# Graph attention layers: query and sum loads move from SyncE to ScalarE, exponentials also in PSUM, another order at the end of a layer

## The diff under test

SyncE keeps only the row fetches; the loads of query windows (`q_win`) and of summed nodes (`nsum`) go to ScalarE's queue. ScalarE reads the first targets of seven windows once a pass, instead of one for each group. The exponentials of a group are taken twice, once into PSUM (`score_ps`) and once into `msg`; VectorE makes the messages of a group from the PSUM copy in one product instead of three, and builds the next one-hot before the clip instead of after it. The last group of a layer is worked with the 3 tiles that it has (`LAST_TILES`) and not with 8; in the last pass the second norm is done by the end of the second group, and after the last group the first norm of the last nodes goes ahead of the second norm of the nodes before them.

```diff
-PIECES = ((0, 3), (3, 6), (6, 8))
+FIRSTS = 8
...
+        score_ps = iota_bank[:, P:P + 2 * TILES * H].rearrange("p (s t h) -> p s t h", s=2, h=H)
...
# SyncE
-                        load_pass(l, 0, j, first_round=True)
+                        fetch_pass(l, 0, j, first_round=True)
...
-                    load_pass(l, ROUNDS, 0, fetch=False)
-                    load_nsum(l, LAST, (l + 1) * GROUPS, QUAD)
...
# TensorE, after the last pass
-                            sum_group(RING - 1, (l + 1) * GROUPS - 1)
+                            sum_group(RING - 1, (l + 1) * GROUPS - 1, LAST_TILES)
+                            turn_h1(b, PAIR)
+                            pe.wait_ge(h1_t_ready, done(b))
+                            turn_attn(m, w)
+                            project_hidden(l, b, PAIR)
+                            project_attn(l, m, m - 2, w)
+                            project_ffn(l, b, PAIR)
+                            return
...
# ScalarE
-                nc.scalar.activation(msg[:, s % 2, :, D:SW], clip[:].rearrange("p (t h) -> p t h", h=H), ACT.Exp,
-                                     scale=DH ** -0.5).then_inc(score_ready, 1)
+                act.wait_ge(msg_ready, done(n - 2))
+                scores = clip[:, 0:tiles * H].rearrange("p (t h) -> p t h", h=H)
+                nc.scalar.activation(score_ps[:, s % 2, 0:tiles], scores, ACT.Exp, scale=DH ** -0.5).then_inc(score_ready, 1)
+                nc.scalar.activation(msg[:, s % 2, 0:tiles, D:SW], scores, ACT.Exp, scale=DH ** -0.5).then_inc(score_kept, 1)
...
+            def load_window(l, first, s, n):
+
+                act.wait_ge(query_spread, done(n - 2))
+                act.dma_start(q_win[:, s % 2, :], q_table[l][bass.ds(first, WIN), :]).then_inc(q_win_loaded[s % 2], 16)
...
-                                copy_onehot_t(s + 1, n + 1)
-                                if fetch:
+                                copy_onehot_t(s + 1, n + 1, following)
+                                if not (last and s >= 2):
+                                    load_window(l, firsts[s + 3], s, n + 2)
+                                if first and s == 0:
+                                    load_nsum(l, i - LAG, l * GROUPS + 4 * i - 2)
+                                if not last:
                                     fetch_rows(l, t, RING * j + s)
-                                exp_scores(s, n)
...
# VectorE
+                last = v.tensor_tensor(msg[:, s % 2, 0:mine, 0:D].rearrange("p t (h d) -> p t h d", h=H),
+                                       kv[:, s, 0:mine, D:2 * D].rearrange("p t (h d) -> p t h d", h=H),
+                                       score_ps[:, s % 2, 0:mine].unsqueeze(3).to_broadcast([P, mine, H, DH]), ALU.mult)
...
+            SECOND_NORM_BY_END = {1: (0, 0, 0, 1, 3, 6, 10, 22)}
+            FIRST_NORM_BY_END = {3: (22,) * 8}
...
                         if not edges:
                             if first:
                                 divide_sums(m, w)
-                            if second:
+                                first_norm(l, i - LAG, m, w, range(5 + RSQRT_STEPS))
+                                second_norm(l, i - LAG - 1, b, wb, range(1), kept)
+                                first_norm(l, i - LAG, m, w, range(5 + RSQRT_STEPS, NORM_STEPS))
+                                second_norm(l, i - LAG - 1, b, wb, range(1, NORM_STEPS), kept)
```

More of the change, by code:

```diff
@@ L218, in gnn @@
         g_dup = sb("g_dup", [P, 4])
-        g_bc = sb("g_bc", [P, P])
-        g_same = sb("g_same", [P, P])
-        g_tmp = sb("g_tmp", [P, P])
+        flat_onehot_f = onehot_f[:].rearrange("p s t c -> p (s t c)")
+        g_bc, g_same, g_tmp = (flat_onehot_f[:, k * P:(k + 1) * P] for k in range(3))
         g_msg = sb("g_msg", [P, SW])
@@ L453, in _, with fetch_pass, load_nsum @@
             zero_sums(0)
[L455 to L468, removed]
-                for s in range(RING):
[L470 to L473, removed]
-                    if fetch:
[L475 to L480, removed]
+            def fetch_pass(l, t, j, first_round=False, last_round=False):
+                for s in range(RING):
+                    fetch_rows(l, t, j, s, first_round, last_round)
+            def load_nsum(l, j, w=PAIR):
                 sp.wait_ge(attn_ready, done(l * ITEMS + j - 1))
@@ L676, in project_edges, with spread_query @@
                 last.then_inc(edge_projected, 1)
-            def spread_query(l, i, s, n):
+            def spread_query(l, i, s, n, tiles=TILES):
                 pe.wait_ge(onehot_t_ready, done(n))
@@ L681, in spread_query, with sum_group @@
                 pe.wait_ge(query_used, done(n - 1))
-                for t in range(TILES):
+                for t in range(tiles):
                     last = pe.matmul(q_bank[:, t, :], onehot_t[:, s % 2, t, :], q_win[:, s % 2, :], start=True, stop=True)
                 last.then_inc(query_spread, 1)
-            def sum_group(s, n):
+            def sum_group(s, n, tiles=TILES):
                 pe.wait_ge(carry_onehot_built, done(n))
@@ L690, in sum_group @@
                 pe.wait_ge(onehot_widened, done(n))
+                pe.wait_ge(score_kept, done(n))
                 pe.wait_ge(msg_ready, done(n))
-                for t in range(TILES):
+                for t in range(tiles):
                     last = pe.matmul(acc, onehot_f[:, s % 2, t, :], msg[:, s % 2, t, :],
-                                     start=False, stop=(t == TILES - 1))
+                                     start=False, stop=(t == tiles - 1))
                 last.then_inc(group_summed, 1)
@@ L772, in one_pass @@
                             if edges:
-                                spread_query(l, i, s, n)
-                                turn_onehot(s + 1, n + 1)
+                                here, following = (LAST_TILES if last_pass and k == RING - 1 else TILES for k in (s, s + 1))
+                                spread_query(l, i, s, n, here)
+                                turn_onehot(s + 1, n + 1, following)
                                 if not (last_pass and s == RING - 1):
-                                    project_edges(l, i + (s + 1) // RING, (s + 1) % RING, n + 1)
+                                    project_edges(l, i + (s + 1) // RING, (s + 1) % RING, n + 1, following)
                             if second and s == 0:
@@ L782, in one_pass @@
                                 turn_attn(m, w)
-                            if second and s == 3 and l + 1 < L:
+                            if not edges and not first and s == 1 and l + 1 < L:
+                                turn_h2(b - 1, PAIR)
+                                project_kvq(l, b - 1, b, PAIR)
+                            if second and (edges or not first) and s == 3 and l + 1 < L:
                                 turn_h2(b, wb)
@@ L830, in _ @@
         def _(act):
-            for done_by_act in (onehot_t_ready, score_ready, onehot_widened, carry_ready, attn_t_ready, h1_t_ready,
+            for done_by_act in (onehot_t_ready, score_ready, score_kept, onehot_widened, carry_ready, attn_t_ready, h1_t_ready,
                                 relu_ready, h2_t_ready, kvq_staged, c_squared, c_h_t_ready, c_kvq_ready,
@@ L870, in store_out, with store_item, copy_onehot_t @@
                 act.dma_start(out[:, bass.ds(j * PAIR, w), :], x_all[:, bass.ds(j * PAIR, w), :]).then_inc(out_stored, 16)
-            def copy_onehot_t(s, n):
+            def store_item(l, j, m, w):
+                if l + 1 < L:
+                    store_kvq(l, j, m, w)
+                else:
+                    store_out(j, m, w)
+            def copy_onehot_t(s, n, tiles=TILES):
                 act.wait_ge(onehot_turned, done(n))
-                nc.scalar.copy(onehot_t[:, s % 2], t_bank[:]).then_inc(onehot_t_ready, 1)
@@ L883, in widen_onehot, with load_firsts @@
+            def widen_onehot(s, n, tiles=TILES):
                 act.wait_ge(onehot_built, done(n))
                 act.wait_ge(group_summed, done(n - 2))
-                nc.scalar.copy(onehot_f[:, s % 2], onehot[:, s % RING]).then_inc(onehot_widened, 1)
-            def write_sums(l, g, s, n, first_write=False):
+                nc.scalar.copy(onehot_f[:, s % 2, 0:tiles], onehot[:, s % RING, 0:tiles]).then_inc(onehot_widened, 1)
+            def load_firsts(i):
+                _, firsts = nc.values_load_multi_w_load_instructions(
+                    firsts_all[0:1, bass.ds(i * FIRSTS, FIRSTS - 1)], engines=[mybir.EngineType.Activation],
+                    min_val=0, max_val=NP_ - 1,
+                    skip_runtime_bounds_check_because="a group's first target is a node, so below N")
+                return firsts
@@ L889, in write_sums @@
+            def write_sums(l, first, s, n, first_write=False):
                 act.wait_ge(group_summed, done(n))
                 nc.scalar.copy(carry[:, s % 2, :], acc).then_inc(carry_ready, 1)
-                _, (first,) = nc.values_load_multi_w_load_instructions(
```

(96 more changed lines are left out.)

102 lines of the change are left out of this document (55 added, 47 removed).

## What the kernel has to compute

```python
def exphormer_layer(h, edge_attr, src, dst, p):
    Qh, Kh, Vh = ((h @ w).reshape(n, H, DH) for w in (wq, wk, wv))
    Eh = (edge_attr @ we).reshape(-1, H, DH)
    s = jnp.sum(Kh[src] * Qh[dst] * Eh, axis=-1, keepdims=True) / np.sqrt(DH)
    score = jnp.exp(jnp.clip(s, -5.0, 5.0))
    msg = Vh[src] * score
    wV = jax.ops.segment_sum(msg, dst, num_segments=n)
    Z = jax.ops.segment_sum(score, dst, num_segments=n)
    h_attn = (wV / (Z + 1e-06)).reshape(n, D)
    h1 = layer_norm(h + (h_attn @ wo + bo), g1, be1)
    ffn = jax.nn.relu(h1 @ w1 + b1) @ w2 + b2
    return layer_norm(h1 + ffn, g2, be2)
```

## The kernel as it stood

| what | value |
|---|---|
| time, median of 3 runs | 4025.0 us (4019.87 to 4026.68) |
| profiled execution: time / span | 4025.55 us / 4023.7 us |
| GpSimd busy, idle before its gathers | 2901.3 us (72%), 1060.1 us |
| TensorE matmuls busy | 3066.2 us (76%) |
| VectorE busy | 2471.6 us (61%) |
| ScalarE busy (without issuing DMAs) | 1005.1 us (25%) |
| granted TensorE clock, mean | 0.715 |

### One profiled run, no edit

The page is one execution under the profiler, slowest core; times in us unless marked ns, Lnnn a source line. Parts: engine busy times, 40 slices in busy tenths (PEclk is TensorE's granted clock), DMA queues, the critical chain, the costliest instruction groups (busy, mean ns, idle before and its releaser), DMA issues.

```text
span 4023.7 us, 96402 instructions
## 1 busy us (share of the span) xinstructions
PE 3066.2 (76%) x21566; PEld 2929.8 (73%) x21566; DVE 2471.6 (61%) x8703; ACT 1005.1 (25%) x2034; POOL 2901.3 (72%) x3060
## 2 busy tenths in 40 slices
PE   6777777777788877777867787787878777787886
PEld 5776776777777767767857676777768777777775
DVE  5466666656566666666744666666665656666666
ACT  4222222222222222222312222222222222222222
POOL 2777777777777777777747777777777777777773
PEclk8777777777777677777756767667676777767677
DMA  7334333333333333333323333333333333333332
GB/s 217 88 91 123 93 86 95 89 91 89 92 91 91 89 95 88 92 93 93 96 53 87 89 90 89 87 91 86 89 91 85 91 85 91 88 88 87 91 88 63
DMA packets 341925, 371.54 MB, mean 92 GB/s; under 512 B 198273, under 2 KB 240386, under 8 KB 341346
## 3 DMA queue, kind: packets, MB, share of 16 engines
q0 software_dynamic: 97472, 199.82, 18.9%
q10 hardware_dynamic: 132288, 126.30, 11.4%
q1 hardware_dynamic: 111714, 41.55, 4.1%
HBM read 329.27 MB, written 38.07 MB: 91 GB/s over the span
## 4 chain that ended last, share of the span: by engine, by line
SPq 73%; issue 18%; PE 4%; DVE 3%; DMA 1%; ACT 0%; ACTq 0%; DVEq 0%
SPq L419 51%; SPq L409 16%; SPq L463 4%; SPq L458 1%; PE q_bank L683 1%; SPq L482 1%; PE e_bank L674 1%; PE acc_bank L693 1%; DMA q_win<-q_table 0%; PE t_bank L667 0%; SPq L462 0%; DMA sums<-carry 0%; PE e_bank L712 0%; PE hid_bank L635 0%; DMA q_table<-msg 0%
## 5 line engine op out<-in xcount | busy, mean ns | idle before, releaser
L559 POOL DMA_INDIRECT kv<-kv_table,src_slot x3046 | 2896.9, 951 | 1060.1 <-issue 1051.7
L683 PE MATMUL q_bank<-q_win,onehot_t 80*128 80x64 f32 x6272 | 1108.8, 351 | 650.0 <-issue 382.6
L683 PEld LDWEIGHTS q_bank<-q_win,onehot_t 80*128 80x128 f32 x6272 | 1052.7, 262 | 722.2 <-issue 621.4
L674 PE MATMUL e_bank<-we_sb,attr 128*128 128x128 f32 x3136 | 710.4, 399 | 139.9 <-DVE prod L1316 125.4
L674 PEld LDWEIGHTS e_bank<-we_sb,attr 128*128 128x128 f32 x3136 | 635.2, 299 | 154.7 <-issue 153.7
L874 ACT CAST onehot_t<-t_bank 80x1024 f32<-80x1024 bf16 x393 | 396.2, 1008 | 1368.7 <-PE t_bank L667 1311.5
L693 PE MATMUL acc_bank<-msg,onehot_f 128*80 128x68 f32 x6272 | 659.8, 273 | 0.8 <-ACT onehot_f L885 0.8
L1328 DVE TENSOR_TENSOR prod<-prod,q_bank 128x512 f32<-128x512 f32 x392 | 269.5, 687 | 628.6 <-PE q_bank L683 624.1
L693 PEld LDWEIGHTS acc_bank<-msg,onehot_f 128*80 128x80 f32 x6272 | 635.5, 191 | 1.0 <-ACT onehot_f L885 1.0
L1351 DVE TENSOR_TENSOR msg<-kv,msg 128x192 f32<-128x192 f32 (+2 forms) x1176 | 319.7, 327 | 261.8 <-ACT msg L879 261.2
L1316 DVE TENSOR_TENSOR prod<-kv,e_bank 128x512 f32<-128x512 f32 (+1 forms) x392 | 262.7, 670 | 295.0 <-DMA kv<-kv_table,src_slot 232.5
(11 more groups left out here) (133 smaller groups left out, 2148.4 us busy)
## 6 DMA issues: line engine op xcount, KB each, us to landing
sp_kv<-kv_table SPq DMA_DIRECT2D x8192, 0.5 KB
attr<-in_edge_attr_t ACTq DMA_DIRECT2D x396, 256.0 KB
kv<-kv_table,src_slot POOLq DMA_INDIRECT x3046
act_kv<-kv_table ACTq DMA_DIRECT2D x2048, 0.5 KB
sums<-carry ACTq DMA_DIRECT2D x392, 21.2 KB
q_win<-q_table SPq DMA_DIRECT2D x392, 20.0 KB
sums<-zeros SPq DMA_DIRECT2D x8, 850.0 KB, 6.9
nsum<-sums SPq DMA_DIRECT2D x94, 68.0 KB
```

The source lines that it names most:

```text
L559: nc.gpsimd.indirect_dma_start(out=kv[:, s, t, :], out_offset=None, in_=kv_table[l][:, :], in_offset=bass.IndirectOffsetOnAxis(ap=src_slot ...
L674: last = pe.matmul(e_bank[:, t::TILES // 2, :], attr[:, s, t * P:(t + 1) * P], we_sb[:, l, :], start=True, stop=True)
L683: last = pe.matmul(q_bank[:, t, :], onehot_t[:, s % 2, t, :], q_win[:, s % 2, :], start=True, stop=True)
```

## A guess before measuring

GpSimd's gathers were taken to bound the layers, with no gather running at the two layer ends. From 4025 us, 25 us inside the layers and 14 us at the ends were subtracted: 3986 us, range 3960 to 4018 us.

## Measured

The kernel now needs 1.4% less time.

The changed kernel took 3967.29 us (median of 4 runs, 3964.67 to 3968.65) beside 4025.84 us of the kernel before on the same chip: a ratio of 0.9856 (95% interval 0.9839 to 0.9873), 58 us less. The prediction was 3986 us, with a range of 3960 to 4018 us.

The account below looks back on a forecast made before the run.

Parts of the forecast that it names:

- GpSimd sets the pace inside the layers: Inside both layers: gathers of 0.95 us, at least 0.30 us apart, need 1274 of 1300 us and 1690 of 1700 us.
- late messages behind late query windows: Inside the layers: GpSimd loses time to late messages; TensorE waited 267 us for windows issued behind row fetches, nearly vanishing.
- Of those 45 us a little over half, 25 us, come back: Inside the layers: gathers regain 25 of some 45 us lost once ScalarE issues query windows two groups ahead.
- Only the time beyond 0.95 us a gather and 0.30 us behind it can be won: Inside the layers: no gather is taken away, so only some 45 us over 3850 us of gathering can be won.
- The layer ends give 14 us: Between the layers (53 us) and after the last gather (50 us): shorter last group and earlier norms save 14 us.
- The 7 us forecast for each end: At each layer end: earlier last group, matmuls and VectorE operations on 3 tiles, and earlier first norm save about 7 us.
- The strongest way to a slower kernel: ScalarE, in order, adds 0.6 us before messages; a quarter of 392 groups paying costs 57 us, giving 4068 us; slower 0.09.

## Looking back

### Why the prediction was right, and where its sum was not

The time was within the range, and the direction and the place of the gain were right; two terms of the sum were off. The main cause of the 58 us is that the loads left SyncE's queue: with them put back there, and all else as changed, the kernel took 4025.4 us, as much as before. Moved alone, without the rest of the change, they gave 33 of the 58 us (3990.8 us).

- *GpSimd sets the pace inside the layers.* This holds for the changed kernel: its chain of work that ended last is 70% gathers. For the kernel before the step failed, if by little: there the chain was 73% SyncE issuing DMAs. The forecast took its loss of some 45 us beyond the gathers for late messages behind late query windows. The windows were late (267 us of waits, none after), but SyncE was also short of time by itself. With all loads used from ScalarE, and SyncE only issuing idle copies of them, 25 us of the gain were lost again. Six passes of four groups took SyncE 236.6 us then, 239.2 us in the kernel before, and the gathers of six passes need 233.8 us. How the rest of the loss comes about no run takes apart.
- *Of those 45 us a little over half, 25 us, come back.* This term was too small: the layers became 45 us shorter (1939.0 + 1915.1 to 1904.9 + 1904.2). The idle time between gathers gave 28.5 us, near the term, and there was hardly more of it: no idle time between two gathers of a layer is longer than 0.5 us any more.
- *Only the time beyond 0.95 us a gather and 0.30 us behind it can be won.* This step failed. The gathers themselves became shorter, by 16.6 us (951 to 946 ns, 3046 times). The exponentials in PSUM did this: the changed kernel with one product that reads them from SBUF has 29.7 us more of gathers and takes 4001.5 us, with three products that read them from PSUM 2.9 us more and 3971.1 us. The forecast had put the mean of the kernel before as a fixed price of a gather, and the PSUM copy nowhere in its sum but as a cost on ScalarE. The changed kernel without this part of the change, with one exponential in SBUF and three products, took 3981.6 us, close to the 3986 us of the sum; that the time stayed in the range with another 14 us, for which the forecast gave no reason, is luck.
- *The Trainium skill* has this in the page "SBUF — State Buffer", section "Who interferes with whom": a VectorE instruction with two inputs in SBUF contends with a GpSimd instruction that reads SBUF, one with a single SBUF input outside the two-port modes does not.
- *The layer ends give 14 us.* They gave 11 (53.0 to 49.2 us between the layers, 49.8 to 42.8 at the end). The steps were those named: the last group began 2.4 us after the last gather's end instead of 8.8 (the forecast's 9 us "after the last gather began" were 9.8), its matmuls took 0.59 us instead of 2.40, and the last nodes' norm began as its matmuls ended. The 7 us forecast for each end came at the end of the kernel; between the layers it was about half of that, 3.8 us, and no run shows why.
- *The strongest way to a slower kernel was ScalarE's order of work, with 0.6 us more ahead of the messages.* It did not come true: the gathers wait for messages once, for 0.3 us, and VectorE waits for the gathers 865.5 us. (A quarter of the 392 groups at 0.6 us would have been 59 us, not 57.)

The parts as measured, one on top of the other: 33 us by the move alone (4023.3 us before in that comparison, 3990.8 with the loads moved), 9 us by the layer ends on top of it (3981.6 us, the changed kernel with the old messages; the timelines gave 11), and 14 us by the new messages (3967.3 us): 56 us, the 58 less the 2.5 us by which the kernel before ran faster in that comparison. They do not add in any order: with the loads back on SyncE the gathers were as short as in the changed kernel, and the time was still that of before.

### What to carry to other kernels

An engine that only issues DMAs can set the pace with no busy time on the page: add up what it issues in one loop, address reads included, and hold it against the time of the engine that seems to be the limit; here a pass of four groups took SyncE 39.9 us, and its gathers take 39.0 us. A mean duration of an instruction is not its floor: where a trace shows the same gather at 0.94 us and at 1.3 us, ask what the other engines do beside the long ones before taking the mean as fixed. When GpSimd's gathers are the limit, one operand of VectorE's products in PSUM can be worth a second exponential: here it was worth 14 us.

### What the runs showed of the hardware that was not expected

A gather on GpSimd was held up by a VectorE product whose two inputs both lie in SBUF: 0.94 us alone, 1.30 us where one began 0.21 us into the product, and the longer the product, the more of it (77 gathers over 1.1 us that began within products of 676 ns, 19 within products of 326 ns, none within the product with one input in PSUM). It was held about to the product's end: with products of 676 ns, gathers that began with 0.55 us of the product left took 0.43 us more than 0.944 us on the mean, with 0.34 us left 0.21 us more, with 0.16 us left 0.04 us more. The 24 that began in the product's first 0.05 us took 0.944 us.

Issuing a DMA of a single row of 512 bytes took SyncE 0.32 us, and with the read of its address 0.40 us, since in the changed kernel 363 rows took 146.09 us. The Trainium skill, "DMA: Bandwidth & Descriptors", section "Issuing engines are not separate DMA queues", says that issuing on several engines only saves the sequencer's time, usually small beside the DMA. The first half fits the runs: the same transfers from ScalarE's queue gave 33 us. A single issue was small here too, 0.33 us for a window; what counted was their sum on one engine, 39.9 us a pass against 39.0 us of gathers.

SyncE pauses once in each turn of its loop of 24 groups, with nothing in the trace to wait for: in the kernel before, its rows end at 1044.40 us and the next window is issued at 1048.05; in the kernel in which SyncE issues idle copies of the loads one such pause is 4.0 us. What it is no run here tells.
